# Two-layer graph network on one core: early row gathers, node groups moved between stages

### What does this kernel compute?

```python
# x: 100000 x 128 f32; 25000 edges (src, dst), sorted by dst
h = relu(layernorm(x))
# three graph convolutions over the edges and a self loop at each node:
#   relu(segment_sum((h @ W)[src] * dinv[src] * dinv[dst], dst) + b), dinv = 1 / sqrt(degree)
x = x + gcn3(gcn2(gcn1(h)))
h = relu(layernorm(x))
# one pooled layer: feat = relu(h @ W_pool + b); maximum over the edges of feat[src] * w;
# rst = h @ W1_self + neigh @ W1_neigh + b1, each row divided by its norm, relu;
# then the mean over the edges of rst[src] * w, W2_self, W2_neigh, b2, relu
x = x + pooled(h)
```

### Which lines change?

The source and destination columns are transposed and copied first, ahead of the rest of the preparation. With them GpSimd gathers the rows of x for edge groups 0, 1 and 2 (24 gathers) before the scatters, and skips them in the first pass. The scratch tiles of the preparation lie in other buffers, so that the gathered rows have their ring places free. Ten of the 52 units of the first pass have no node step; the table stage has 44 units instead of 40, the last stage 32 instead of 28 (two of the 28 were empty), and round 2 has 29 instead of 32 (three of them empty).

```diff
+            dve.tensor_copy(q_out[:, 0, :], q_int[:, 0, :])
+            dve.tensor_scalar(q_out[:, 1, :], d, float(N - 1), None, ALU.min).then_inc(p_q, 1)
...
             last.then_inc(p_ends, 1)
+            dve.wait_ge(p_T, 4)
+            copy_columns(dve, 0, 2).then_inc(p_tables, 1)
...
-            dve.tensor_copy(q_out[:, 0, :], q_int[:, 0, :])
-            dve.tensor_scalar(q_out[:, 1, :], d, float(N - 1), None, ALU.min)
...
+        def prep_pe_first(pe):
+
+            pe.wait_ge(consts_set, 7)
+            pe.wait_ge(p_q, 1)
+            columns_of(pe, 0, 2)
...
+        GATHERED_AHEAD = 3
+
+        def first_gathers_ahead(pool, limit):
+
+            pool.wait_ge(p_tables, 1)
+            for c in turns()[0:GATHERED_AHEAD]:
+                first_gather_xd(pool, c, limit)
+                first_gather_xs(pool, c, limit)
...
-        UNITS = {"table": 40, "first": 52, 1: 28, 2: 32, 3: 28, 4: 28, "last": 28}
+        UNITS = {"table": 44, "first": 52, 1: 28, 2: 29, 3: 28, 4: 28, "last": 32}
+
+        NODES_IN = {k: list(range(UNITS[k])) for k in UNITS}
+        NODES_IN[2] = []
+        NODES_IN["first"] = [u for u in range(52) if u not in range(4, 50, 5)]
...
             const_pool(pool)
+            first_gathers_ahead(pool, Limit(pool, x))
             limit = Limit(pool, node_table)
-            pool.wait_ge(p_tables, 1)
+            pool.wait_ge(p_tables, 2)
...
+            prep_pe_first(pe)
+            run(part, unit, 3, 0)
...
             for c in turns():
-                first_gather_xd(pool, c, limit)
-                first_gather_xs(pool, c, limit)
+                if c.g >= GATHERED_AHEAD:
+                    first_gather_xd(pool, c, limit)
+                    first_gather_xs(pool, c, limit)
                 if c.g == 0:
                     landed(pool, t_scattered)
                 first_gather_pg(pool, c, table_limit)
```

More of the change, by code:

```diff
@@ L33, with __init__, unit, run @@
 class Unit:
-    def __init__(self, i, u, n, mult):
-        self.i, self.u, self.n, self.mult = i, u, n, mult
+    def __init__(self, u, n, mult):
+        self.u, self.n, self.mult = u, n, mult
     def at(self, lag, half=0):
[L41 to L45, removed]
-class Part:
[L52 to L72, removed]
-    for u in range(first, end):
[L75 to L82, removed]
+        g = self.mult * (self.u - lag) + half
+        return [Turn(g, g // RING, g % RING)] if 0 <= g < self.n else []
+NO_GROUPS = Unit(0, 0, 0)
+class Part:
+    def __init__(self, n, mult, where=None, shift=0):
+        self.n, self.mult, self.where, self.shift = n, mult, where, shift
+    def unit(self, u):
+        if self.where is None:
+            return Unit(u + self.shift, self.n, self.mult)
+        if u not in self.where:
+            return NO_GROUPS
+        return Unit(self.where.index(u) + self.shift, self.n, self.mult)
+def run(parts, program, end, first=0):
+    for u in range(first, end):
+        program(*(part.unit(u) for part in parts))
 def gnn_kernel(nc, x, src, dst, edge_weight, W, B, out):
@@ L181, in gnn_kernel @@
         kept = sb("kept", [P, KEPT, TILES, P])
-        lent_so_far = [0, 0]
+        free = ([cols(buf[k]) for k in range(1, 11)]
+                + [ring[k][:, :, :, :].rearrange("p s j d -> p (s j d)") for k in range(2, 7)])
+        lent_of = [0] * len(free)
         def lent(rows, n):
[L186 to L191, removed]
+            for k, room in enumerate(free):
+                if lent_of[k] + n <= (ROWS if k < 10 else RING * ROWS):
+                    at = lent_of[k]
+                    lent_of[k] += n
+                    return room[0:rows, at:at + n]
+            assert False
         def lent_parts(rows, k, n):
@@ L775, in prep_factors, with copy_columns @@
                     rest = q_rest[:, k, :]
-        def prep_tables(dve):
-            dve.wait_ge(p_T, 14)
-            for a in range(7):
+        def copy_columns(dve, first, end):
+            for a in range(first, end):
                 for k in range(2):
@@ L785, in prep_tables @@
                     if a < 3:
-                        dve.tensor_copy(edge_i[:, a, k::2], col)
+                        last = dve.tensor_copy(edge_i[:, a, k::2], col)
                     else:
-                        dve.tensor_copy(edge_f[:, (WEIGHT, DINV, D2L, MEAN)[a - 3], k::2], col)
+                        last = dve.tensor_copy(edge_f[:, (WEIGHT, DINV, D2L, MEAN)[a - 3], k::2], col)
                     if a == 4:
                         last = dve.tensor_copy(edge_t[:, k::2, 1], col)
-            last.then_inc(p_tables, 1)
+            return last
+        def prep_tables(dve):
+            dve.wait_ge(p_T, 14)
+            copy_columns(dve, 2, 7).then_inc(p_tables, 1)
         def prep_act(act):
@@ L795, in prep_act, with columns_of @@
             act.activation(Q["sd"][:, :], Q["deg"][:, :], ACT.Sqrt).then_inc(p_act, 1)
[L797 to L800, removed]
+        def columns_of(pe, first, end):
+            for a in range(first, end):
                 for k in range(2):
@@ L804, in prep_pe @@
                                  q_out[:, a, k * P:(k + 1) * P], ident[0:CR, 0:CR]).then_inc(p_T, 1)
+        def prep_pe_first(pe):
+            pe.wait_ge(consts_set, 7)
+            pe.wait_ge(p_q, 1)
+            columns_of(pe, 0, 2)
+        def prep_pe(pe):
+            pe.wait_ge(p_q, 2)
+            columns_of(pe, 2, 7)
         xs_ring, xd_ring, a_ring, b_ring, c_ring, d_ring, z_ring = ring[0:7]
@@ L1513, in last_scattered @@
                 pool.wait_ge(t_scattered[s], due(t_scattered[s], FOUR * places(EG, s)))
-        UNITS = {"table": 40, "first": 52, 1: 28, 2: 32, 3: 28, 4: 28, "last": 28}
-        NODE_UNITS = {"table": UNITS["table"], "first": UNITS["first"], 1: UNITS[1], 2: 0, 3: UNITS[3], 4: UNITS[4], "last": UNITS["last"]}
+        UNITS = {"table": 44, "first": 52, 1: 28, 2: 29, 3: 28, 4: 28, "last": 32}
+        NODES_IN = {k: list(range(UNITS[k])) for k in UNITS}
+        NODES_IN[2] = []
+        NODES_IN["first"] = [u for u in range(52) if u not in range(4, 50, 5)]
         NODES, n = {}, 0
         for k in UNITS:
-            NODES[k] = Part(NG, 1, NODE_LAG, n, NODE_UNITS[k])
-            n += NODE_UNITS[k]
+            NODES[k] = Part(NG, 1, NODES_IN[k], n)
+            n += len(NODES_IN[k])
         assert n >= NG + NODE_LAG
[L1523 to L1526, removed]
+        EDGES = {"first": Part(EG, 1), 1: Part(EG, 2), 2: Part(EG, 2), 3: Part(EG, 2), 4: Part(EG, 2)}
         def table_sp(sp):
@@ L1539, in table_sp @@
             prep_loads(sp)
-            units(0, 2, part, unit)
+            run(part, unit, 2, 0)
             bias_save(sp)
             prep_zeros(sp)
-            units(2, 3, part, unit)
+            run(part, unit, 3, 2)
             bias_tiles(sp)
             prep_ends(sp)
-            units(3, 4, part, unit)
+            run(part, unit, 4, 3)
             prep_carries(sp)
-            units(4, 5, part, unit)
+            run(part, unit, 5, 4)
             prep_roots(sp)
-            units(5, 6, part, unit)
+            run(part, unit, 6, 5)
             bias_blocks(sp)
-            units(6, 8, part, unit)
-            run(sp, UNITS["table"] // RING, part, unit, 2)
+            run(part, unit, 8, 6)
+            run(part, unit, UNITS["table"], 8)
         def table_pool(pool):
@@ L1600, in table_dve @@
             dve.wait_ge(consts_set, 7)
-            units(0, 3, part, unit)
+            run(part, unit, 3, 0)
             prep_between(dve)
-            units(3, 4, part, unit)
+            run(part, unit, 4, 3)
             prep_degrees(dve)
             prep_factors(dve)
-            units(4, 5, part, unit)
+            run(part, unit, 5, 4)
             prep_tables(dve)
-            units(5, 8, part, unit)
-            run(dve, UNITS["table"] // RING, part, unit, 2)
+            run(part, unit, 8, 5)
+            run(part, unit, UNITS["table"], 8)
         def table_act(act):
@@ L1637, in table_act @@
             act.wait_ge(consts_set, 7)
-            units(0, 4, part, unit)
+            run(part, unit, 4, 0)
             prep_act(act)
-            units(4, 8, part, unit)
-            run(act, UNITS["table"] // RING, part, unit, 2)
+            run(part, unit, 8, 4)
+            run(part, unit, UNITS["table"], 8)
         def table_pe(pe):
@@ L1664, in table_pe @@
             pe.wait_ge(consts_set, 7)
-            units(0, 3, part, unit)
+            prep_pe_first(pe)
+            run(part, unit, 3, 0)
             pe.wait_ge(bias_out, BIAS_OUT)
-            units(3, 4, part, unit)
+            run(part, unit, 4, 3)
             prep_pe(pe)
-            units(4, 8, part, unit)
-            run(pe, UNITS["table"] // RING, part, unit, 2)
+            run(part, unit, 8, 4)
+            run(part, unit, UNITS["table"], 8)
         passed("table", "first", EG, [], {"scattered": (FOUR, 0)})
@@ L1696, in unit @@
                     store_rows(sp, c, F["h"], table[4], d_ring, d_out, EP)
```

(54 more changed lines are left out.)

### What did one profiled run look like?

How to read it: one execution, slowest core, us unless ns; L and a number is a source line. 1 busy time by engine, 2 the same in 40 slices (tenths; PEclk the granted TensorE clock), 3 DMA queues, 4 the chain that set the end, 5 groups by cost and what they waited for, 6 DMA issues and landing times.

```text
span 2664.7 us, 57449 instructions
## 1 busy us (share of the span) xinstructions
PE 2427.0 (91%) x14763; PEld 1763.5 (66%) x14763; DVE 2162.5 (81%) x9010; ACT 1996.6 (75%) x5479; POOL 1826.6 (69%) x1785
## 2 busy tenths in 40 slices
PE   3999569999999999999999788789999999999991
PEld 1666347777777777767777566567777677776661
DVE  6888469999999999969999676668888688887881
ACT  2999558888888888877767576677888756567990
POOL 0777777777777777627774777646665376777776
PEclk9999879999999999999999888989999999999995
DMA  2222236666666666547887689957777555673331
GB/s 54 74 80 81 51 96 169 170 175 173 173 172 170 169 173 176 161 140 206 233 230 194 190 235 295 297 165 229 222 228 227 157 151 162 195 202 124 121 109 51
DMA packets 517485, 445.08 MB, mean 167 GB/s; under 512 B 69115, under 2 KB 419572, under 8 KB 517159
## 3 DMA queue, kind: packets, MB, share of 16 engines
q1 hardware_dynamic: 458982, 351.95, 45.0%
q0 software_dynamic: 56448, 88.86, 12.7%
q10 hardware_dynamic: 1728, 0.59, 0.1%
HBM read 228.60 MB, written 214.16 MB: 166 GB/s over the span
## 4 chain that ended last, share of the span: by engine, by line
PE 66%; POOL 18%; issue 8%; DVE 2%; DMA 2%; SPq 2%; ACT 2%; POOLq 1%; ACTq 0%; DVEq 0%
PE bank L279 12%; POOL node_table L862 8%; PE bank L428 5%; POOL out L862 5%; PE bank L295 5%; POOL ring L856 5%; PE bank L542 4%; PE bank L414 4%; PE bank L917 4%; PE bank L497 4%; PE bank L404 4%; PE bank L1450 4%; PE bank L515 4%; PE bank L1451 3%; PE bank L980 3%
## 5 line engine op out<-in xcount | busy, mean ns | idle before, releaser
L856 POOL DMA_INDIRECT ring<-table,edge_i x784 | 805.7, 1028 | 470.4 <-issue 269.9
L279 PE MATMUL bank<-ident,buf 128*128 128x128 f32 x3136 | 440.6, 279 | 89.7 <-DVE n_nm L522 48.9
L279 PEld LDWEIGHTS bank<-ident,buf 128*128 128x128 f32 x3136 | 365.0, 143 | 198.3 <-issue 187.2
L856 POOL DMA_INDIRECT ring<-x,edge_i x392 | 392.0, 1000 | 119.4 <-issue 119.4
L479 ACT ACTIVATE buf<-ring,n_shift,n_rs 128x128 f32<-128x128 f32 x784 | 322.1, 492 | 1.2 <-DVE n_shift L471 1.2
L386 ACT ACTIVATE buf<-ring,n_shift,n_rs 128x128 f32<-128x128 f32 x784 | 321.4, 486 | 0.4 <-DVE n_shift L378 0.4
L862 POOL DMA_INDIRECT node_table<-edge_t,edge_i x196 | 202.3, 1032 | 118.9 <-DVE edge_t L790 59.5
L908 DVE TENSOR_TENSOR_SCAN buf<-seg_ring,buf,bank 128x512 f32<-128x512 bf16 x192 | 244.2, 1272 | 39.5 <-PE bank L279 15.6
L856 POOL DMA_INDIRECT e_pg<-node_table,edge_i x196 | 221.7, 1131 | 59.7 <-issue 59.7
L515 PEld LDWEIGHTS bank<-ones_col,buf 128*128 128x128 f32 x1568 | 202.0, 194 | 71.3 <-issue 63.9
L428 PE MATMUL bank<-w_gcn,buf 128*128 128x128 f32 x1568 | 230.7, 291 | 0.0
(11 more groups left out here) (177 smaller groups left out, 5580.8 us busy)
## 6 DMA issues: line engine op xcount, KB each, us to landing
table<-ring SPq DMA_DIRECT2D x370, 256.0 KB, 3.6
ring<-x SPq DMA_DIRECT2D x196, 256.0 KB
out<-ring SPq DMA_DIRECT2D x196, 256.0 KB
seg_ring<-segment_rows SPq DMA_DIRECT2D x245, 128.0 KB
ring<-table SPq DMA_DIRECT2D x76, 256.0 KB
x_dst<-ring SPq DMA_DIRECT2D x49, 256.0 KB, 2.9
ring<-table,edge_i POOLq DMA_INDIRECT x784
ring<-x_dst SPq DMA_DIRECT2D x49, 256.0 KB, 5.8
```

The lines of the kernel that those rows point to most:

```text
L279: last = pe.transpose(to[:, j * P:(j + 1) * P], rows[:, j, :], ident[:, :])
L856: pool.indirect_dma_start(out=to[:, c.s, j, :], out_offset=None, in_=from_, in_offset=index_of(k, c, j), bounds_check=limit.register, oob_ ...
```

### How long did it take before?

| | before |
|---|---|
| measured, median of 3 | 2667.43 us |
| profiled execution | 2666.52 us, span 2664.7 us |
| PE busy | 2427.0 us (91%) |
| VectorE busy | 2162.5 us (81%) |
| ScalarE busy | 1996.6 us (75%) |
| GpSimd busy | 1826.6 us (69%) |
| the chain that ended last | PE 66%, POOL 18%, issue 8% |

### Did it help?

Change in run time: +3.0%.

The changed kernel takes 2746.66 us (median of 4, 2743.93 to 2752.25) against 2668.52 us before in the same comparison: a ratio of 1.0297, with a 95% interval of 1.0275 to 1.0318. It is about 3% slower, where about 1.4% faster was forecast.

A forecast was written before the change was run, and what follows sets the result against it. The prediction took GpSimd, as tight as TensorE before the change, to set the first pass's pace afterwards. It summed 2667 - 50 (first pass) + 13.5 (last stage) = 2630 us, range 2612 to 2648.

The forecast's parts named there:

- three stages change: Whole kernel: table stage, first pass and last stage change; units dropped from round 2 were empty, so nothing is counted there.
- Gathering ahead: Before the scatters: 24 gathers of 1.30 us fit GpSimd's 59.5 us idle time, columns ready near 29 us; 31 us gained.
- The pace of the first pass: First pass: GpSimd goes from 16.2 to 15.9 us a group, giving 14 us over 46 groups.
- The tail: End of the first pass: a node-free unit 49 cuts it by 7 us.
- the 50 of the sum: First pass: ends about 50 us sooner, from 31 + 14 + 7.
- The last stage: Last stage: six more effective node units delay the all-rows-stored marker the last two groups' scatters need; about 13.5 us lost.
- the one way to a slower kernel: Early gathers push scatters back 31 us and GpSimd keeps 16.2 us a group: about 2674 us; slower has chance 0.02.

### Why was the prediction wrong?

- **The main cause was left out of the sum.** The prediction said that three stages change (table, first pass, last), and of round 2 only that the units dropped from it were empty, so round 2 stood at nothing in the sum. But the change also issues round 2's root loads (9 KB a group, the operand of a small matmul) a unit earlier in SyncE's program, and that costs 94 us: round 2 went from 298.0 to 391.9 us. With the two root loads put back alone the kernel took 2653.0 us; with them moved alone, in the kernel before, 2757.9 us. The step that failed was to take round 2 as untouched, without going through each engine's order in it.
- **The mechanism is a wait in an issuing queue, not the load.** There are four places for roots and two groups a unit, so a load issued one unit before its use has to wait for the product that TensorE makes at the end of its unit just before. SyncE issues in order, so the loads of x at dst, 4 to 6 us to landing in the chain, stood behind the wait, and TensorE's next products need what VectorE does behind those: a loop of 14.5 and 16.6 us in the two turns read, 391.9 / 24.5 = 16.0 us a unit over the round, where 298.0 / 24.5 = 12.2 us was the pace before. SyncE's waits for that product grew from 16.0 us in four waits to 189.0 us in 22. With eight places for the roots and the loads still early the waits were 2.1 us and the kernel took 2644.7 us.
- **Gathering ahead: right.** 31 us was forecast for moving 24 gathers of 1.30 us into GpSimd's idle time before its scatters. The first early gather started at 26.99 us (29 was estimated) and the first scatter at 64.22 us, no later than before (64.70). With the root loads put back the kernel took 2682.4 us without the early gathers and 2653.0 with them: 29.4 us.
- **The pace of the first pass: the 14 us did not come.** This is the second step that failed. The prediction had GpSimd go from 16.2 to 15.9 us a group once TensorE was relieved, a value taken between 16.2 and the 15.6 of twelve gathers of 1.30 us, with no row for it. It stayed at 16.3 us (after: 46 groups of 12 gathers from 346.10 to 1096.48 us), and at 16.26 us without the early gathers. GpSimd paced this pass already, and not because of TensorE: what lies between 15.6 and 16.2 us are gathers of over 1.00 us. What they take beyond 1.00 us comes to 27.7 us in the first pass before and 27.3 in the 46 groups after; 21.0 and 22.2 us of that fall on gathers that end about 0.81 us behind a scan of VectorE over the edges, which a node-free unit still has. The node-table gathers also started 3.6 us later than the first gather before (330.37 against 326.73 us), since the wait for the last scatters to land, once hidden behind gathers of x, now stands open.
- **The tail: the direction was right, the size is not settled.** From GpSimd's last gather of the first pass to round 1 it was 50.9 us and is 42.5, 8.4 us less, where 7 was forecast for a node-free unit 49. But the same code varies: the kernel before with only its root loads moved had 48.3 us, and the three other kernels with node-free units 43.8, 45.1 and 46.7. That makes about 5 us on average; unit 49 alone was not tried. In all, the first pass gave 31.3 us instead of the 50 of the sum (its terms add up to 52).
- **The last stage: right.** Six more node units put the marker that all rows are stored behind the last two groups' scatters: 11.85 us of waiting in the trace and 14.0 us for the stage; 13.5 was forecast. Since the pass that was relieved was paced by GpSimd, next to nothing stands against this loss: without the early gathers and with the root loads put back, round 1 began at 1169.75 us, against 1170.22 before the change, and the kernel was 0.6% slower than before (2682.4 against 2665.8 us).
- **The sum without the root loads** was forecast at 2630 us and measured at 2653.0, which is still above the range of 2612 to 2648; the missing pace and the open wait are most of the gap. Of the one way to a slower kernel that the prediction named, with a chance of 0.02, half came: GpSimd kept its 16.2 us a group, but the early gathers did not push the scatters back. The loss came by a way that it did not have.

### What carries over to other kernels?

Before a load is issued earlier, count the places of its ring and ask whose end frees the place. Here, with two groups a unit and four places, a load moved from the unit of its use to the unit before it had to wait in nearly each unit for the product at the end of the unit just before, with every other transfer of SyncE's queue behind it. Either add places (here four more, 2644.7 us) or keep the later slot (2653.0 us). And relieve an engine only where it alone sets the pace: here GpSimd ran at the same period without waits, so the node units taken out of the first pass gained it nothing (16.18 and 16.26 us a group) and cost 14.0 us in the last stage.

### What did the runs show of the hardware?

A gather by GpSimd that starts while VectorE is in a scan is stretched until shortly behind the scan's end. Timeline of the kernel before, VectorE's scan and GpSimd's gather (start us, duration us):

```profile
902.63 1.25 DVE L908 TENSOR_TENSOR_SCAN buf<-seg_ring,buf 128x512 f32<-128x512 bf16 x1
```

```profile
903.25 1.44 POOL L856 DMA_INDIRECT e_pg<-node_table,edge_i  x1 [0.30 <-issue]
```

and of the kernel after:

```profile
727.40 1.25 DVE L908 TENSOR_TENSOR_SCAN buf<-seg_ring,buf 128x512 f32<-128x512 bf16 x1
```

```profile
727.58 1.89 POOL L856 DMA_INDIRECT ring<-x,edge_i  x1 [0.30 <-issue]
```

The gathers, 1.00 us otherwise, end 0.81 and 0.82 us behind the scan's end (904.69 against 903.88; 729.47 against 728.65), whichever table they read. In the first pass before, and in the one after, this happened to all 45 gathers that started inside a scan at least 0.3 us before its end. A shorter operation with both operands in SBUF (the core's memory for tiles), the node step's last addition, does the same to a gather, and one of the same length that reads TensorE's output (`bank`, in PSUM) does not; both in the kernel before:

```profile
905.87 0.69 DVE L559 SCALAR_TENSOR_TENSOR ring<-ring 128x512 f32<-128x512 f32 x1
907.41 0.69 DVE L1034 SCALAR_TENSOR_TENSOR ring<-bank,e_rs 128x512 f32<-128x512 f32 x1
```

```profile
906.29 1.13 POOL L856 DMA_INDIRECT e_pg<-node_table,edge_i  x1 [0.30 <-issue]
907.73 1.00 POOL L856 DMA_INDIRECT e_pg<-node_table,edge_i  x1 [0.30 <-issue]
```

Over that first pass 43 gathers end about 0.87 us behind this addition (5.7 us of stretching), and of the 86 that started at least 0.3 us before the end of one of two operations of 0.69 us with an operand in `bank` (L1034, L1261) none was stretched.

That fits the Trainium skill, "SBUF — State Buffer", section "SBUF: two separate sides": VectorE and GpSimd share a pair of ports under an exclusive lock, which a VectorE operation with two SBUF inputs also takes against a GpSimd operation that reads SBUF, and the loser is blocked for the whole instruction. The trace agrees with its 0.44 and 0.89 us of stretching.

The stretching comes to 27.7 / 49 = 0.57 us a group, which is the way from 15.6 to the 16.2 us that the first pass takes. A kernel without the scan beside the gathers was not tried, so that the pace would then be 15.6 us is not shown.

It was also unexpected how far a load of 9 KB can reach: moved by one unit it took 94 us, three times what 24 gathers made ahead had brought (29.4 us).
